# The lead-in of a three-part transformer kernel: who zeroes the stacks, when the weights are made, and where the second batch's projections stand

### What is the reference?

```python
xn = layernorm(x)                       # x: 8 batches x 512 tokens x 256, float32
x  = x + linear_attention(xn) + ffn(xn)

def ffn(x):
    x = x + attention(rmsnorm(x, g1), wq, wk, wv, wo)   # 16 heads of 16, 4 kv heads, rope, causal softmax
    x = x + moe(rmsnorm(x, g2), gate, w1, w2, w3)       # top 2 of 4 experts
    return x
```

### What was edited?

ScalarE copies a column of zeros into the stacks, one set at the very start and the other behind the first front's casts, where GpSimd had four memsets. GpSimd's other memsets move ahead of its program, and it issues the load of the next batch's x as soon as the rows of this one are made, ahead of its parts. VectorE makes the weights' high parts after the first statistics and before the rows; the low parts stay behind the rows. In step 1 the values, the statistics, the rows and all of the front of batch 1 stand ahead of all the maxima of batch 0, on every engine. The semaphores of the stacks' loads are doubled, one pair for each set.

```diff
             if first(m):
+                out.append(("values", 0, 0))
+                out += [("stats", 0, k) for k in range(3)] + [("rows", 0, k) for k in range(2)]
+                out += [("front", n, k) for n in range(NF) for k in range(2)]
+                out += [("max", i // 6, i % 6) for i in range(NM_)]
+                return out + [("shift", 0, 0)]
...
-                        pe.wait_ge(stacked[i // (6 * NU // 2)], 16 * STACKS * (m + 1))
+                        pe.wait_ge(stacked[par][i // (6 * NU // 2)], 16 * STACKS * (m // 2 + 1))
...
                     nc.scalar.copy(xrT[0][:, n, :], front_bank(e, n)).then_inc(front_hi, 1)
+                    if first(f) and n == KT - 1:
+                        zero_stacks(1)
...
                     nc.vector.tensor_scalar(vin[:, 1, :], vt[:], RMS_EPS, None, ALU.add).then_inc(stats_ready, 1)
+                    if first(f):
+                        prepare_weights(dve)
...
                     if first(f) and k:
-                        prepare_weights(dve)
+                        split_weights()
...
         def zero_stacks(i):
-            nc.gpsimd.memset(qs[i][:].bitcast(F32), 0.0)
-            nc.gpsimd.memset(kp[i][:].bitcast(F32), 0.0).then_inc(zeros_ready, 1)
+            nc.scalar.copy(qs[i][:].rearrange("p u t -> p (u t)"), zcol[:].broadcast_to([P, NU * S]))
+            nc.scalar.copy(kp[i][:].rearrange("p a g t -> p (a g t)"), zcol[:].broadcast_to([P, 2 * NKV * S])).then_inc(zeros_ready, 1)
...
-            if not first(f):
-                pool.wait_ge(xr_ready, NJ * f)
-                pool.dma_start(x_sb[:], x_v[f]).then_inc(x_loaded, 16)
             pool.wait_ge(stats_ready, f + 1)
             nc.gpsimd.tensor_tensor(inv[:].rearrange("p a j -> p (a j)"), vin[:].rearrange("p a j -> p (a j)"),
                                     mhalf[:], ALU.pow).then_inc(roots_ready, 1)
-            if first(f):
-                nc.gpsimd.memset(causal[:, 0:S - P], 0.0).then_inc(causal_zero, 1)
...
-                zero_stacks(0)
-                zero_stacks(1)
+            if f < B - 1:
+                pool.wait_ge(xr_ready, NJ * f + NJ)
+                pool.dma_start(x_sb[:], x_v[f + 1]).then_inc(x_loaded, 16)
             parts_steps.start(f)
...
         def _(act):
+            act.wait_ge(pool_ready, 1)
+            zero_stacks(0)
             program(act, act_part)
```

More of the change, by code:

```diff
@@ L108, in softmax_attention @@
         zrow = sb("zrow", [2, 1, S])
+        zcol = sb("zcol", [P, 1])
         x_sb = sb("x_sb", [P, NJ, D])
@@ L145, in softmax_attention @@
         weights_loaded = sem("weights_loaded")
-        pool_prep = Steps(sem("pool_prep_step"), 2)
+        pool_prep = Steps(sem("pool_prep_step"), 1)
         dve_prep = Steps(sem("dve_prep_step"), 2)
@@ L149, in softmax_attention @@
         zeros_ready = sem("zeros_ready")
+        pool_ready = sem("pool_ready")
         ones_loaded = [sem(f"ones_loaded{i}") for i in range(2)]
@@ L161, in softmax_attention @@
         parts_stored = sem("parts_stored")
-        stacked = [sem(f"stacked{i}") for i in range(2)]
+        stacked = [[sem(f"stacked{i}{h}") for h in range(2)] for i in range(2)]
         shift_psum = sem("shift_psum")
@@ L170, in softmax_attention @@
         exp_done = sem("exp_done")
-        causal_zero = sem("causal_zero")
         pv_done = sem("pv_done")
@@ L217, in exp @@
                         ready.extend(quad(u // 2 - 1))
+            if first(m):
+                out.append(("values", 0, 0))
[3 more added lines that the diff above has]
+                return out + [("shift", 0, 0)]
             for i in range(NM_):
@@ L267, in sync_part @@
             if f is not None and e is None:
+                sp.wait_ge(pool_ready, 2)
                 sp.wait_ge(zeros_ready, 2 - par)
@@ L300, in load_stacks @@
             sp.dma_start(q[SHIFT_ROW:SHIFT_ROW + 65:64, us, :],
-                         zrow[:].broadcast_to([2, NU // 2, S])).then_inc(stacked[half], 16)
+                         zrow[:].broadcast_to([2, NU // 2, S])).then_inc(stacked[1 - par][half], 16)
             sp.wait_ge(parts_stored, 16 * (3 * f + 2 + half))
@@ L306, in load_stacks @@
                     src = qk_d[1 - par][h, 0:NH * HD, :].rearrange("(u a c) t -> a c u t", a=2, c=HD)
-                    sp.dma_start(q[64 * a + r:64 * a + r + HD, us, :], src[a][:, us, :]).then_inc(stacked[half], 16)
+                    sp.dma_start(q[64 * a + r:64 * a + r + HD, us, :], src[a][:, us, :]).then_inc(stacked[1 - par][half], 16)
                 for r, h in PARTS_K:
                     src = qk_d[1 - par][h, NH * HD:(NH + NKV) * HD, :].rearrange("(g c) t -> c g t", c=HD)
-                    sp.dma_start(k[64 * a + r:64 * a + r + HD, a, gs, :], src[:, gs, :]).then_inc(stacked[half], 16)
+                    sp.dma_start(k[64 * a + r:64 * a + r + HD, a, gs, :], src[:, gs, :]).then_inc(stacked[1 - par][half], 16)
         def pe_part(pe, f, m, e, t, par):
@@ L475, in dve_part @@
                     if first(m):
-                        dve.wait_ge(zeros_ready, 1)
+                        dve.wait_ge(pool_ready, 2)
                     if not (isinstance(m, int) and m < 2):
@@ L530, in dve_part @@
                     dve.wait_ge(max_psum, NM_ * m + i + 1)
-                    if first(m) and i == 0:
-                        dve.wait_ge(causal_zero, 1)
                     w = (j + 1) * P
@@ L586, in prepare_weights @@
             hi, lo = wA
-            q = raw[:, :, 0:D]
-            def halves(ap):
-                return ap.rearrange("p k (h c) -> p k h c", c=HD)
             for kt in range(KT):
@@ L604, in prepare_weights, with split_weights @@
             dve_prep.link(dve, nc.vector.tensor_copy(wO[0][:], on2[:, 0:KT, :]))
+        def split_weights():
+            hi, lo = wA
             for kt in range(KT):
@@ L693, in _ @@
         def _(pool):
-            pool_prep.link(pool, nc.gpsimd.memset(mhalf[:], -0.5))
             pool.dma_start(x_sb[:], x_v[0]).then_inc(x_loaded, 16)
+            nc.gpsimd.memset(zcol[:], 0.0).then_inc(pool_ready, 1)
+            nc.gpsimd.memset(mhalf[:], -0.5)
+            for i in range(2):
+                nc.gpsimd.memset(v32[i][:], 0.0)
+            pool_prep.link(pool, nc.gpsimd.memset(causal[:, 0:S - P], 0.0))
+            for i in range(2):
+                nc.gpsimd.memset(v32[i][:, :, :, HD:HD + 1], 1.0)
+            nc.gpsimd.memset(ones, 1.0)
+            nc.gpsimd.memset(zrow[:], 0.0).then_inc(pool_ready, 1)
             program(pool, pool_part)
```

### What does the profiler show before the change?

The page is one execution under the profiler, slowest core; times in us unless marked ns, Lnnn a source line. Parts: engine busy times, 40 slices in busy tenths (PEclk is TensorE's granted clock), DMA queues, the critical chain, the costliest instruction groups (busy, mean ns, idle before and its releaser), DMA issues. The chain is left out here.

```text
span 1672.1 us, 28018 instructions
## 1 busy us (share of the span) xinstructions
PE 1510.0 (90%) x10280; PEld 1206.2 (72%) x10280; DVE 894.5 (53%) x2146; ACT 594.7 (36%) x1244; POOL 499.0 (30%) x375
## 2 busy tenths in 40 slices
PE   1589999999999689999999999965799999999997
PEld 1466666666765467878878778855688888888886
DVE  7486776776763256555465365585233333333332
ACT  0014444444546324342343242220334333334333
POOL 4332213213200044352343342221133333333332
PEclk9679999999999989999999999987899999999999
DMA  2553254245240334344244342012952222222221
GB/s 70 108 109 81 56 96 103 55 87 114 54 77 15 104 115 136 117 131 132 86 144 116 103 123 53 5 26 65 316 157 38 39 39 39 38 35 38 39 39 26
DMA packets 96243, 138.84 MB, mean 83 GB/s; under 512 B 10880, under 2 KB 61824, under 8 KB 96112
## 3 DMA queue, kind: packets, MB, share of 16 engines
q1 hardware_dynamic: 76720, 106.89, 24.1%
q0 software_dynamic: 19392, 30.16, 9.9%
HBM read 79.18 MB, written 57.28 MB: 82 GB/s over the span
## 5 line engine op out<-in xcount | busy, mean ns | idle before, releaser
L1903 PE MATMUL ps<-W,xT 128*128 x1206 | 318.1, 399 | 7.8 <-DMA W<-w_scratch 7.8
L459 ACT ACTIVATE prob<-ps 128x512 f32<-128x512 f32 x320 | 188.0, 600 | 209.7 <-PE ps L392 205.2
L1903 PEld LDWEIGHTS ps<-W,xT 128*128 128x128 f32 x1206 | 213.7, 190 | 43.3 <-issue 8.7
L1999 DVE TENSOR_TENSOR h<-sl,ps 128x256 f32<-128x256 f32 x201 | 84.7, 421 | 283.1 <-ACT sl L1969 283.1
L1878 POOL DMA_INDIRECT out<-yo,qs x67 | 106.3, 1587 | 307.4 <-ACT yo L1981 287.3
L360 PE MATMUL ps<-kp,qs 128*128 128x512 f32 (+3 forms) x512 | 171.3, 387 | 23.5 <-DMA kp<-qk_scratch 15.3
L540 DVE CUSTOM_DVE_ANT_0 ps<-ps,causal 128x512 f32<-128x512 f32 (+1 forms) x256 | 157.4, 637 | 52.2 <-PE ps L360 50.9
L1969 ACT ACTIVATE sl<-ps 128x256 f32<-128x256 f32 x201 | 77.0, 383 | 249.0 <-PE ps L1903 249.0
L360 PEld LDWEIGHTS ps<-kp,qs 128*128 128x128 f32 x512 | 95.3, 203 | 81.1 <-issue 43.8
L386 PE MATMUL ps<-qs,kp 128*128 128x512 f32 (+3 forms) x512 | 137.5, 334 | 1.4 <-DMA qs<-negT 1.4
L78 PE MATMUL ps<-W,hT 128*128 x402 | 129.6, 322 | 0.1
(11 more groups left out here) (262 smaller groups left out, 3475.7 us busy)
## 6 DMA issues: line engine op xcount, KB each, us to landing
W<-w_scratch SPq DMA_DIRECT2D x72, 256.0 KB, 5.8
qk_scratch<-qk SPq DMA_DIRECT2D x24, 512.0 KB, 2.8
qs<-qk_scratch SPq DMA_DIRECT2D x96, 128.0 KB
rt<-in_L_ffn_w SPq DMA_DIRECT2D x24, 384.0 KB, 4.6
w_scratch<-whi SPq DMA_DIRECT2D x24, 384.0 KB, 2.8
w_scratch<-wlo SPq DMA_DIRECT2D x24, 384.0 KB, 2.8
kp<-qk_scratch SPq DMA_DIRECT2D x96, 64.0 KB
x_sb<-in_L_attn_x POOLq DMA_DIRECT2D x8, 512.0 KB, 6.5
```

The source lines that it names most:

```text
L459: nc.scalar.activation(o, w, ACT.Exp, scale=HD ** -0.5).then_inc(exp_done, 1)
L1903: last = nc.tensor.matmul(ps[:, HB + s % 3, :], l, r, start=(n == 0), stop=(n == 5))
L1999: nc.vector.tensor_tensor(h32[s % 2], sl[s % 2], ps[:, HB + s % 3, 256:512], ALU.mult).then_inc(h_ready, 1)
```

### How fast was the old version?

| what | before |
|---|---|
| median of 3 runs (range) | 1678.56 us (1672.74 to 1679.67) |
| the profiled execution's own time, its span | 1673.94 us, 1672.1 us |
| TensorE busy, mean granted clock | 1510.0 us (90%), 0.961 |
| VectorE, ScalarE, GpSimd busy | 894.5, 594.7, 499.0 us |
| each of the four 128x4096 memsets of GpSimd, from 13.1 to 27.4 us | 3.5 to 3.7 us |
| the normalised rows (L507) of batches 0 and 1, all eight | 11.0 us |
| first maxima start | 64.6 us |

### Faster or slower?

Faster: a run takes 1.1% less time than it did.

The changed kernel took 1659.17 us, median of 4 runs (1653.84 to 1664.44), against 1679.12 us before (median of 4). The ratio is 0.9889, with a 95% interval of 0.9868 to 0.9911: 1.1% faster. The profiled execution took 1656.6 us, its span is 1654.8 us, and TensorE's mean granted clock is 0.966 (0.961 before).

What follows compares the result with a forecast made beforehand. VectorE, held back by GpSimd's memsets, was taken to pace the first 36 us. Projections 15 us earlier, maxima 6, their pass ending near 90 instead of 104, stacks 2 to 3 more: 17 to 19 us, 1660 us (1650 to 1670).

Steps and rivals of the forecast that it cites:

- the memsets had stretched VectorE's rows and casts: Lead-in: four rows take 9.55 us beside GpSimd's memsets, 1.45 in the second batch; projections then start at about 21 us.
- the weights' data: Lead-in: inputs of the weights' first parts, there by an estimated 9 to 11 us; those parts need about 4 us.
- the gap: TensorE's 14.8 us idle behind the first projections, until the stacks land; second batch's projections fill it, maxima start at 59.
- the maxima's pass: First batch's maxima: loses about 10 us of VectorE's projection work, shrinks from 40 to 30 or 32, ends near 90.
- one window of 15 us: In the maxima's pass of the kernel before: VectorE is busy for 14.28 of 15 us.
- the second batch's stacks: After the maxima's pass: already loaded by then, which saves some 2 to 3 us more.
- everything behind: The kernel after the lead-in: moved forward unchanged, by about 17 to 19 us.
- The way to the other side: Weights land late and the maxima's pass, at half TensorE clock, takes as long without the projections: about 1679 us.

### Why was the prediction right, and where a size was off?

The main cause of the measured gain is that GpSimd no longer zeroes the stacks beside VectorE. With the zeroing moved to ScalarE as the only edit of the kernel before, the first projection started at 22.9 instead of 36.0 us and the kernel took 1665.3 instead of 1676.6 us, a ratio of 0.992 (0.989 to 0.995). With everything else of the change kept and the memsets put back on GpSimd, the first projection fell back from 20.2 to 34.3 us and the first exponential from 93.8 to 108.8.

- That the memsets had stretched VectorE's rows and casts, and the first projection would start at about 21 us: right. It started at 20.2; the four rows took 1.38 us instead of 9.55. The reason was read from the same operation in the second batch, where it ran short. In the kernel with the memsets put back a single 128x384 scaling took 14.2 us beside them. The Trainium skill, in "SBUF — State Buffer", section "Who interferes with whom", says that a copy, cast or tensor_scalar of VectorE in a 2-port mode and a GpSimd operation take one shared pair of ports by an exclusive lock, the later one being blocked and not slowed, and that ScalarE waits on no one. The traces agree, though no row names the mode: a 128x128 cast took 3.6 us beside a memset, and with the zeroing on ScalarE as the only edit 0.22 us, both with no copy of ScalarE beside it and under one. The copies themselves took the same 3.6 us whether VectorE was idle or busy.
- That the weights' data would be there by an estimated 9 to 11 us: right, though the estimate was given without a row. VectorE waited for the constants until 9.66 us and scaled the weights at 10.21 without a wait.
- That the second front could not fill the gap at once, and the maxima would start near 59 us, only 6 us earlier: right; they started at 58.3, 6.3 us earlier. GpSimd's parts ended at 37.4 us (39 forecast), the second roots began at 37.7, the second batch's projections at 44.5 (45 forecast) and took 13.8 us (13.6 forecast).
- That the maxima's pass would shrink from 40 to 30 or 32 us by the projections' work on VectorE: the mechanism was right, the size off. The pass, from the first maxima to the shift (the maxima with their sign turned, which the exponentials need), took 27.6 us. Interleaved it had taken 40.1 us in the changed kernel with the old order, where VectorE was busy for 34.96 us and so waited for 5.1; alone it kept VectorE busy for 26.23 of 27.60. So 8.7 us of work went, where about 10 were forecast, and with them 3.8 us of waiting, for which the sum has no term. The prediction had read VectorE's load from one window of 15 us, in which it was busy for 14.28; over the whole pass before it was busy for 35.37 of 39.57.
- That the second batch's stacks would be loaded already and save 2 to 3 us more: right; from the shift to the first exponential it took 7.9 us instead of 10.5. All three kernels with the new order took 7.9 there, and the two others with the old order 10.2 and 11.4.
- That everything behind would move forward unchanged: right for the softmax stage, which took 446 us from its first exponential to its last transpose in both kernels. So 20.9 us were gained at the first exponential where 17 to 19 were forecast; by the medians it is 20.0 us, by the two profiled spans 17.3, and the time was 1659.2 us for a forecast of 1660. That the time came within 1 us is in part luck: in the traces the lead-in gained 2 to 4 us more than forecast, and the stages behind gave back 3.3.
- The way to the other side, late weights and a pass no shorter at half clock: did not occur. The granted clock in the pass was 0.98, so the changed kernel alone could not settle it. In the kernel with the memsets put back the same pass had a clock of 0.63 and took 29.4 us, still 10 shorter than interleaved.

What the prediction did not tell apart is how little of the gain belongs to the new order. The changed kernel with the old order took 1658.0 us, a ratio of 0.9885 (0.9855 to 0.9915) to 0.9889 for the changed one, and its first exponential came 3.6 us later. On the kernel before, the new order alone cost time: 1681.4 us for 1676.6, a ratio of 1.0027 (1.0009 to 1.0045), since the second x was then loaded behind GpSimd's parts and landed at 60.8 us. The early load and the weights' new place were not run alone, but the traces bound the load's share. With the memsets on GpSimd and the new order in both, the kernel that also has the early load started its first projection 1.8 us earlier (34.3 for 36.1) and its first exponential 10.5 us earlier (108.8 for 119.3); the 8.7 us between lie behind the first projection, where the load is the difference left. So the early load is what keeps the order from costing time. With the old order it is worth less: from the kernel before with ScalarE's zeroing alone to the changed kernel with the old order, the first projection gained 2.7 us and the first exponential 6.3 (103.7 to 97.4), which leaves 3.6 behind it.

### What carries over to other kernels?

When an operation takes many times longer in one place than in another with the same shape, look at what the neighbouring engine does at that moment: here four GpSimd memsets stood over VectorE's critical chain, and an idle ScalarE could do the zeroing in the same 3.6 us apiece. In a pipeline's filling steps a gain at the start is kept when everything behind hangs on it, so look there first: here the earlier start with the early load was worth 17.3 us at the first exponential, and filling the gap 3.6. Before pulling work into a gap, follow its inputs: the work can only fill the gap if its load is issued ahead of it.

### What did the runs show of the hardware that was not expected?

VectorE's operation was not let in between back-to-back memsets. With the four memsets behind each other on GpSimd, in the changed kernel with the memsets put back, one scaling of 128x384 lasted through all of them. The view of the tile `rc` in that kernel, times in ns (shortest, median, longest) and first and last start:

```profile
L593 DVE TENSOR_SCALAR rc<-rc,g1c x2: 412/7294/14177, 10.5 to 10.8; 128x384 f32<-128x384 f32 x2
```

Two operations of one form took 412 and 14,177 ns. In the kernel before, VectorE did get in between two memsets; its timeline:

```profile
16.57 3.65 POOL L572 MEMSET kp<- 128x4096 f32 x1
16.69 3.67 DVE L507 TENSOR_SCALAR xr<-x_sb,mv,sc 128x256 f32<-128x256 f32 x1
20.16 3.65 POOL L571 MEMSET qs<- 128x4096 f32 x1
20.28 3.61 DVE L578 CAST identb<-ident 128x128 bf16<-128x128 f32 x1
20.41 3.54 DVE L579 CAST maskb<-causal 128x128 bf16<-128x128 f32 x1
```

One of the normalised rows and then a pair of casts lasted for one memset each, and these memsets took 3.65 us instead of 3.50. Why VectorE got in there and not here stays open. The operation that stood waiting differs, but a row is a TENSOR_SCALAR as the scaling is.

Small operations suffer in the same way beside GpSimd's arithmetic. In the changed kernel the second batch's statistics run beside GpSimd's parts; the timeline there:

```profile
8.57 0.16 DVE L510 TENSOR_TENSOR vt<-vt,mv 128x4 f32<-128x4 f32 x1
...
36.15 1.26 POOL L648 TENSOR_TENSOR qk<-rc,qk 128x512 fp32r<-128x512 f32 x1
...
36.35 1.09 DVE L510 TENSOR_TENSOR vt<-vt,mv 128x4 f32<-128x4 f32 x1
```

The same 128x4 product takes 0.16 us in the first batch and 1.09 us beside GpSimd's operation, with which it ends. The Trainium skill, in "SBUF — State Buffer", section "Who interferes with whom", says that a VectorE operation with two inputs in SBUF contends with a GpSimd operation that reads SBUF; this row agrees.
